# Gather products in pairs of tiles behind every quarter, in place of four tiles behind every second quarter

## The edit

The gather products of the next unit stood behind the outer products of the second and the fourth quarter, four tiles each time. Now two tiles stand behind the outer products of each quarter. The waits stay with the first tile of a half, the signal with its last; the number and the order of the gather products among themselves are the same.

```diff
+IN_QUARTER = [2, 2, 2, 2]
...
-            def gather_half(u, half):
-
-                pe.wait_ge(src_hots, u + 1)
-                pe.wait_ge(picks, 2 * u + half)
-                for t, tile in enumerate(HALVES[half]):
-                    at = P * tile
+            def gather_tiles(u, first, n):
+
+                for tile in range(first, first + n):
+                    half = 0 if tile in HALVES[0] else 1
+                    t, at = tile - HALVES[half][0], P * tile
+                    if t == 0:
+                        pe.wait_ge(src_hots, u + 1)
+                        pe.wait_ge(picks, 2 * u + half)
                     for c in range(WHOLE):
                         for k in range(SPLITS):
                             pe.matmul(gathered_ps(t), src_hot[u % 2][:, c, at:at + P], table_parts[:, c, k, :],
                                       start=(c == 0 and k == 0), stop=False, skip_group_check=True)
                     mm = pe.matmul(gathered_ps(t), src_hot[u % 2][:, WHOLE, at:at + P], table_rest[:, :],
                                    start=False, stop=True, skip_group_check=True)
-                mm.then_inc(gathered, 1)
+                    if tile == HALVES[half][-1]:
+                        mm.then_inc(gathered, 1)
...
-                gather_half(0, 0)
-                gather_half(0, 1)
+                gather_tiles(0, 0, ONEHOT)
...
                         outer_sums(Q)
-                        if q % 2 == 1 and u + 1 < UNITS:
-                            gather_half(u + 1, q // 2)
+                        if u + 1 < UNITS:
+                            gather_tiles(u + 1, sum(IN_QUARTER[:q]), IN_QUARTER[q])
```

## What the kernel has to compute

```python
h = silu(edge_attr @ W1 + b1)                     # 8 -> 64 per edge
We = (h @ W2 + b2).reshape(-1, 16, 16)
msg = einsum('ei,eio->eo', x[src], We)            # x[src]: one row of 16 per edge
summed = segment_sum(msg, dst, num_segments=3125) # dst is sorted
cnt = segment_sum(ones_like(dst), dst, num_segments=3125)
out = layernorm(summed / maximum(cnt, 1)[:, None] + x @ root + bias) * ln_w + ln_b
x = layernorm(x + silu(out + x))
# then two GIN layers: segment_sum(x[src], dst) and two small linear maps each,
# log_softmax, and a last layernorm
```

## The kernel as it stood

| | |
|---|---|
| time, median of 3 (lowest to highest) | 776.06 us (775.34 to 776.15) |
| profiled execution: time, span | 779.97 us, 778.2 us |
| TensorE products busy | 652.8 us (84%) |
| VectorE busy | 558.0 us (72%) |
| ScalarE busy | 563.0 us (72%) |
| GpSimd busy | 418.6 us (54%) |
| granted TensorE clock, 100 to 608 us | 1.00 |

### One profiled run, no edit

How to read it: one execution, slowest core, us unless ns; L and a number is a source line. 1 busy time by engine, 2 the same in 40 slices (tenths; PEclk the granted TensorE clock), 3 DMA queues, 4 the chain that set the end, 5 groups by cost and what they waited for, 6 DMA issues and landing times.

```text
span 778.2 us, 32326 instructions
## 1 busy us (share of the span) xinstructions
PE 652.8 (84%) x13129; PEld 579.7 (74%) x13129; DVE 558.0 (72%) x1801; ACT 563.0 (72%) x1565; POOL 418.6 (54%) x412
## 2 busy tenths in 40 slices
PE   0028999999999999999999999999999989198891
PEld 0028888888888888888888888888888875097781
DVE  4856878778777877777787778777777857873233
ACT  0447999999999999999999999999999970101002
POOL 0885677767767766776677767677776300000000
PEclk9977999999999999999999999999999985589795
DMA  9542222222222222222132222222222130100000
GB/s 283 167 152 77 50 62 61 64 47 63 60 61 51 67 59 51 60 59 65 45 66 58 60 51 66 59 52 59 59 67 45 49 78 9 13 4 3 3 4 12
DMA packets 46368, 47.11 MB, mean 61 GB/s; under 512 B 22194, under 2 KB 29617, under 8 KB 45831
## 3 DMA queue, kind: packets, MB, share of 16 engines
q1 hardware_dynamic: 33159, 41.60, 18.4%
q0 software_dynamic: 13056, 3.37, 5.3%
HBM read 39.17 MB, written 5.74 MB: 58 GB/s over the span
## 4 chain that ended last, share of the span: by engine, by line
PE 40%; ACT 40%; DVE 10%; issue 8%; DMA 1%; SPq 1%; ACTq 0%; DVEq 0%
PE bank L724 14%; ACT dense_src L1051 14%; ACT adjacency L1030 9%; ACT z_sb L1042 8%; PE bank L780 7%; PE bank L901 7%; ACT hid_now L1020 5%; PE bank L771 5%; PE bank L740 2%; ACT groups_sb L1056 2%; PE bank L726 2%; DVE conv_to_node L1377 1%; ACT ea_part L1014 1%; DVE ea_left L1253 1%; DMA columns_sb<-in_columns 1%
## 5 line engine op out<-in xcount | busy, mean ns | idle before, releaser
L627 POOL DMA_INDIRECT x_src<-in_x_rows,src_all_sb x408 | 418.4, 1025 | 191.8 <-issue 129.2
L1051 ACT ACTIVATE dense_src<-iota_all,sign_bias 128x128 bf16<-128x128 f16 x816 | 263.3, 417 | 1.5 <-issue 1.5
L724 PE MATMUL bank<-table_parts,src_hot 128*128 128x128 bf16 x3672 | 244.7, 222 | 14.7 <-DVE picked L1283 14.2
L724 PEld LDWEIGHTS bank<-table_parts,src_hot 128*128 128x128 bf16 x3672 | 222.6, 99 | 21.8 <-issue 15.0
L1030 ACT ACTIVATE adjacency<-bank 128x600 fp8e4<-128x600 f32 x204 | 145.9, 715 | 48.0 <-PE bank L780 45.9
L1283 DVE TENSOR_TENSOR picked<-bank,mask 128x512 f32<-128x512 f32 x102 | 70.6, 692 | 121.4 <-issue 78.9
L771 PE MATMUL bank<-x_slot,hid_now 64*65 64x64 f32 x3264 | 142.7, 226 | 16.1 <-ACT z_sb L1042 11.3
L1297 DVE TENSOR_SCALAR dense_key<-iota_all,tile_key 128x150 bf16<-128x150 f16 x816 | 155.4, 262 | 0.0
L771 PEld LDWEIGHTS bank<-x_slot,hid_now 64*65 64x65 f32 x3264 | 117.4, 137 | 31.1 <-issue 25.3
L1042 ACT ACTIVATE z_sb<-bank 65x512 f32<-65x512 f32 x204 | 124.3, 609 | 0.9 <-PE bank L771 0.9
L1265 DVE TENSOR_SCALAR src_hot<-src_l,columns_sb 128x1024 bf16<-128x1024 f16 x204 | 92.7, 497 | 0.0
(11 more groups left out here) (169 smaller groups left out, 447.3 us busy)
## 6 DMA issues: line engine op xcount, KB each, us to landing
stack<-ea_parts SPq DMA_DIRECT2D x306, 48.0 KB
src_l<-l_rows SPq DMA_DIRECT2D x51, 256.0 KB
x_src<-in_x_rows,src_all_sb POOLq DMA_INDIRECT x408
ea_parts<-ea_part SPq DMA_DIRECT2D x9, 544.0 KB, 2.8
ea_flat<-in_edge_attr_flat SPq DMA_DIRECT2D x3, 1088.0 KB, 12.5
dst_all_sb<-in_dst_all SPq DMA_DIRECT2D x1, 408.0 KB, 3.2
tile_bases_sb<-in_tile_bases SPq DMA_DIRECT2D x1, 408.0 KB, 4.7
src_low<-in_side_bases SPq DMA_DIRECT2D x2, 204.0 KB, 5.1
```

Of the source, the lines that this page charges most:

```text
L627: pool.indirect_dma_start(out=x_src[b][:, t, :], out_offset=None, in_=table_x, in_offset=bass.IndirectOffsetOnAxis(ap=src_all_sb[:, UNIT * ...
L724: pe.matmul(gathered_ps(t), src_hot[u % 2][:, c, at:at + P], table_parts[:, c, k, :], start=(c == 0 and k == 0), stop=False, skip_group_ch ...
L1051: ins = act.activation(dense_src[Q % AHEAD][:, t, :], iota_l[:, 0:P], ACT.Sign, bias=sign_bias[:, tile:tile + 1])
```

## Measured

Faster: a run takes 5.3% less time than it did.

| | before | after |
|---|---|---|
| time, median | 776.11 us | 736.23 us |
| lowest to highest | 775.34 to 778.75 us | 734.98 to 736.59 us |
| ratio to before | 1 | 0.947 (95% interval 0.9449 to 0.9491) |
| profiled execution: time, span | 779.97, 778.2 us | 734.98, 733.2 us |
| one unit, first count eviction to the next unit's | 11.27 us | 10.45 us |

The kernel is 39.9 us faster. Of the 45.0 us between the two profiled spans, 565.90 - 523.76 = 42.1 us lie between the first and the last unit, 50 units apart; 1.7 us lie ahead of the loop and 1.1 us behind it.

A forecast was written before the change was run, and what follows sets the result against it. ScalarE, waiting 0.92 us a unit, set the 11.27 us pace; without that wait TensorE would become the second limit. A new pace of 10.65 us, 0.62 us less in about 51 units, saves 32 us: 744 us, range 734 to 758 us.

The forecast's parts named there:

- ScalarE's wait for the group products: At each unit's first count eviction: a 0.92 us wait, to go as counts and group products start about 1.12 us earlier.
- Without that wait ScalarE needs 10.35 us a unit: In the loop: ScalarE's unit of 11.27 us less its 0.92 us wait leaves 10.35 us.
- TensorE becomes the second limit, at 10.6 to 10.8 us: In the loop: moved tiles fill TensorE's 0.40 us waits; with refills of about 0.1 us it needs 10.6 to 10.8 us.
- The feared new wait: TensorE's second-half first tile waits for VectorE's pick of the first half; 1.2 us late each unit would give about 780 us.

## Review

### Why the prediction was right, and where its terms were off

Forecast were 744 us, from 734 to 758 us; measured were 736.23 us.

**The main cause, as forecast: ScalarE's wait for the group products.** Each of the 51 units had a chain that ran over ScalarE for three quarters, then over TensorE's outer products of the fourth quarter, four gather tiles of 0.56 us each, counts and group products, and back to ScalarE's first count eviction. Moving two tiles one quarter earlier took 1.12 us out of it, more than the wait of 0.92 us. With the second half of the tiles split alone the kernel took 746.74 us, where the kernel before took 776.99 us; with one tile moved in place of two it took 750.89 us and the unit fell by one tile's 0.56 us, to 10.71 us. With the first half split alone it took 776.04 us: those tiles were not in the chain.

**The first half's split: not priced.** The forecast took both moves as one. Alone the first half's split is worth nothing; once the chain through the fourth quarter is short it is worth 746.74 - 736.23 = 10.5 us. Without tiles behind the first quarter, TensorE reaches the second quarter's outer products before ScalarE has evicted the sums of the first, loses 0.23 us (1.11 us from counts to outer products, 0.88 us in the changed kernel), and then carries them through all eight tiles to the group products. The moved tiles put that time to use.

**"Without that wait ScalarE needs 10.35 us a unit": too much by 0.12 us.** The forecast subtracted the idle time that the row shows, 0.92 us. But it counts from the end of the instruction before, and ScalarE's instructions overlap. By start times, the eviction came 2.21 us behind the start of the sign instructions, and 1.17 us in quarters without a wait: it was 1.04 us late, and 11.27 - 1.04 = 10.23 us. The kernel with fewer gather products and half of the group products ran at 411.07 - 400.84 = 10.23 us a unit. On this the Trainium skill (ScalarE: Activation LUTs, section What ACT_TABLE_LOAD costs) gives an overlap of about 93 ns between successive activations; here it was about 0.13 us, since sign instructions of 1.30 us were followed after 1.17 us.

**"TensorE becomes the second limit, at 10.6 to 10.8 us": the step that was off, in size and in kind.** The forecast took 0.40 us a unit from the list of waits as the idle time that the moved tiles could fill, added about 0.1 us of refill behind each of the two waits, which no row showed, and came to a unit 0.62 us shorter. The unit got 0.82 us shorter; 0.20 x 51 = 10 us covers the 8 us between 744 and 736. TensorE's counts and outer products in the kernel before, third and fourth quarter, show the size from start to start:

```profile
410.10 0.43 PE L740 MATMUL bank<-dense_key,dense_src 128*128 128x150 bf16 x4
...
410.58 0.69 PE L771 MATMUL bank<-x_slot,hid_now 64*65 64x64 f32 x16
411.20 0.44 PE L740 MATMUL bank<-dense_key,dense_src 128*128 128x150 bf16 x4
...
412.32 0.69 PE L771 MATMUL bank<-x_slot,hid_now 64*65 64x64 f32 x16 [0.21 <-ACT z_sb L1042]
```

From counts to outer products it is 0.48 us behind a quarter with gather tiles, and 1.12 us behind one without: 0.64 us lost, close to the 0.62 us priced. What was left out is the same loss behind the other quarter without tiles, the first: 407.24 - 406.13 = 1.11 us in the kernel before, so the 0.23 us from above, which the list of waits does not show at all. With only the second half split they were still lost, and the unit was 10.64 us, almost the 10.65 us forecast for the whole change.

And TensorE's work is not what stops the gain. With three of ten gather products left out of every tile, 1.33 us less a unit, the kernel took 734.23 us, no measurable difference. What stops it is a shorter round trip: ScalarE evicts the fourth quarter's sums, TensorE makes 1.08 us of group products from them, and only then may ScalarE evict the next counts, 0.23 us later than it could (1.40 us behind the start of the sign instructions, 1.17 us in a quarter without group products). With half of the group products left out as well, the time fell to 722.23 us, 12 us less, where 0.23 x 51 = 11.7 us had been worked out.

The changed kernel has both limits within hundredths of a microsecond of one another. Its group products start 0.38 us behind the counts, against 0.36 us in the kernel before, where TensorE had nothing to wait for there. So TensorE's own work is an estimated 10.43 us and the round trip 10.45 us. Whether the full gather with shorter group products would reach 10.23 us was not tried.

The Trainium skill (Perfetto Trace Analysis, section Identifying the Most-Contended Engine) says that the busy share of products is not a good measure of how close TensorE is to its peak rate, and names the busy share of weight loads, beside the share of the peak arithmetic, in its place. No run here measures the distance from the peak. As signs of what holds the kernel both busy shares failed: products were busy for 523.75 of 523.76 us and weight loads for 480.56 us (92%), and leaving out 1.33 us of gather products a unit changed nothing.

**The feared new wait did not come, but only just.** The first tile of the second half needs VectorE's pick of the first half. The pick ended 0.15 us ahead of it, and TensorE shows no wait for it in the steady loop; from the start of the outer products ahead of it (403.80 us) the tile follows after 404.42 - 403.80 = 0.62 us, where the next quarter's, which needs no pick, takes 406.65 - 406.02 = 0.63 us.

### What to carry to other kernels

When an engine waits once a period, follow the chain around the whole period and ask which of the moved pieces stand in it: here half of the move was worth nothing alone and a quarter of the gain together with the other half. A piece of work that is ready early is best put where its engine would otherwise arrive too soon, not in front of the products that another engine waits for. Read lateness from start to start, against a period of the same instructions without the wait; idle times behind overlapping instructions are too small, and can hide a wait wholly, on ScalarE as on TensorE. And before a full engine is called the limit, take some of its work away.

### What the runs showed of the hardware

GpSimd's eight indirect gathers take 0.94 us and 0.30 us of issue each, 10.0 us a unit, if none is stretched. In the changed kernel two of the eight took 1.10 and 1.24 us in every unit, so that they filled 10.44 us with no wait at all, as if GpSimd set the pace; in the kernel with a unit of 10.23 us only one was stretched, to 1.15 us, and they filled 10.23 us. The stretching follows the loop's phase. What stretches them no run here shows. In the changed kernel the last gather ended at 570.22 us and VectorE first used rows of that unit at 583.46 us, so that the stretching cost nothing.

TensorE's gather tiles of ten products with a weight load each follow at 0.56 us, 56 ns a product of 128 columns, at a granted clock of 1.00 (2.4 GHz). The Trainium skill (TensorE: Matmul & The Clock Gate, section Back-to-back issue gap) gives about 81 ns for such a stream of weight loads and products and about 56 ns for a product counted without its weight load; here the stream keeps the lower figure.
